# Sums per pair of tiles in the third edge stage of a four-layer graph network, with five fewer groups gathered ahead

## The chip, the cores and the metric

The kernel runs on one core of one Trainium2 chip. The metric is the device time of one launch in microseconds (us); lower is better. Five engines work side by side: PE (TensorE, the matrix engine), DVE (VectorE), ACT (ScalarE), POOL (GpSimd) and SP (SyncE). Here POOL almost only issues indirect DMAs (gathers and scatters of table rows), and SP issues the plain ones.

## What is computed

Four graph layers run one after another over 50,000 nodes of 128 floats and 25,000 edges sorted by `dst`. Each adds its result to `x`. The second edge stage belongs to layer L1, and the third, which the change is about, to layer L2:

```python
h = jnp.maximum(_layernorm(x, axis=-1), 0.0)
x = x + _L2_gnn_ref(h, edge_index, edge_weight1, ...)
# within it:
e_in = jnp.concatenate([h[row], h[col], edge_attr], axis=1)   # row = src, col = dst
m = jax.nn.silu(e_in @ eW1 + eb1)
m = jax.nn.silu(m @ eW2 + eb2)
agg = jax.ops.segment_sum(m, row, num_segments=h.shape[0])    # sums over edges of one src
n_in = jnp.concatenate([h, agg], axis=1)
out = jax.nn.silu(n_in @ nW1 + nb1) @ nW2 + nb2
```

The kernel multiplies each message by the lower part of `nW1` before it sums, so the table of sums of this layer has 256 columns.

## The kernel before

Nodes are worked on in 98 groups of 512 rows, edges in 49 groups of 512 (four tiles of 128 edges, J = 4). The stages follow one another with a barrier between two: `edges0`, `edges1_nodes1`, `edges2`, `nodes2`, `edges3`, `nodes3`. In the profiled execution they start at about 0, 903, 1847, 2701, 3210 and 3856 us.

**An edge stage.** POOL gathers the rows of the edges' source and, where needed, target nodes (line 738, one indirect DMA for a tile and side, so four or eight for a group). DVE and ACT normalize them, PE turns and maps them, and the messages of a group are summed per source node. A segment sum is made of two parts. Within a group, PE multiplies 128x128 blocks of an "equal" matrix (block (j, k) tells which edges of tile k have the source of an edge of tile j) with the messages (`sums_over_group`, line 919). It uses the ten blocks with k >= j. Only the first edge of the group with a given source scatters to its row of the table, the others to spare rows. The sums are then added to the table by a scatter with an add (line 752, four DMAs for a group). Two scatters of different groups may hit the same row, so `scatter(grp)` on POOL waits first until all scatters of earlier groups have landed (`s.scattered`), and then until the target rows (`s.to_ready`) and ACT's copy of the sums (`s.total_ready`, line 941) are there. Within a group the four DMAs go out without waiting for one another.

**Which rows are first.** For the source keys this is worked out once, in `edges0`, on DVE: `first_rows_in_steps` compares the keys over all ten blocks (line 832), ranks them, and keeps the row numbers in `src_row`. `known_rows` (line 886) copies them out again in `edges2` and `edges3`.

**Rows at hand.** `AHEAD` (line 1115) lists 32 groups, those below 42 whose number is not 3 modulo 4. Their target rows are gathered into `held_rows` at the end of `edges1_nodes1`, when POOL has no more edges (line 1542, four DMAs for a group), and POOL waits for them all before that stage ends. In `edges2` such a group needs four gathers and the other 17 need eight.

**The order in `edges2`.** On POOL, `pool_edges` issues gather(grp) and then scatter(grp - 4) for each grp. On the other engines, `in_turn` runs one turn for each group: in a turn PE does `turn` of group g + 1, `second_map` of g, `first_map` of g + 1, `third_map` of g and `sum_up` of g. DVE in a turn takes the moments of the group gathered last (g + 2, line 155), compares keys (`compare`, line 1804), adds the weight term (`add_weight`, line 1823), copies half of the messages (`message`, line 1832) and takes moments of node rows (line 1838). ACT normalizes (line 205), does the two silus (lines 1929, 1937), copies the other half of the messages (line 1945) and copies the sums out (line 941). Four slots of rows and four of sums are in use.

Of the kernel before, what the change touches and what calls it, by code (L numbers as in the profile page):

```python
# [12 lines left out]
P = 128  # L13
# [207 lines left out]
def build(nc, a, out):  # L221

    with ExitStack() as whole:
# [19 lines left out]
        g.src_row = keep("src_row", [P, ET])  # L243
        g.spare = keep("spare", [P, J])
# [473 lines left out]
def pool_edges(pool, s, g_, layer, used, lead=4, extra=0, held=()):  # L718
# [23 lines left out]
    def scatter(grp):  # L742
        if grp >= 1:
            pool.wait_ge(s.scattered, grp * (16 * J))
        else:
            all_zeroed(pool, g_, layer)
        pool.wait_ge(s.to_ready, grp + 1)
        pool.wait_ge(s.total_ready, grp + 1)
# [68 lines left out]
def first_rows_in_steps(dve, s, g_, across, w, chain, keep=None, into=None):  # L817
# [4 lines left out]
    def of_group(i, b):  # L822
# [7 lines left out]
        for j in range(J):  # L830
# [9 lines left out]
        chain.wait(dve, grp)  # L840
        chain.done(dve.scalar_tensor_tensor(out=w.row[:, :], in0=w.rank[:, :], scalar=1.5, in1=w.first[:, :],
# [5 lines left out]
        chain.wait(dve, grp)  # L847
        if keep is not None:
# [9 lines left out]
def first_rows(dve, s, g_, across, w, chain, keep=None):  # L858
    return whole(first_rows_in_steps(dve, s, g_, across, w, chain, keep))
# [10 lines left out]
ROW_STEPS = 5  # L870


def row_space(sb, junk=True):
    q = Parts()
    q.junk = sb("junk", [P, BLOCKS]) if junk else None
# [6 lines left out]
def known_rows(dve, s, g_):  # L882

    def of_group(i, b):
        total_free(dve, s, i, b)
        dve.tensor_scalar(s.to[:, total_slot(s, i, b), :], g_.src_row[:, bass.ds((RING * i + b) * J, J)], 0.0, None,
# [26 lines left out]
def sums_over_group(pe, s, b, to, messages):  # L913
# [3 lines left out]
    for j in range(J):  # L917
        for k in range(j, J):
            ins = pe.matmul(to(j), pairs(s.equal[:, b % 2, :], k)[:, j * P:(j + 1) * P], messages(k),  # L919
                            start=(k == j), stop=(k == J - 1))  # L920
    return ins
# [23 lines left out]
def edges0(nc, g, q):  # L945

    with ExitStack() as ctx:
# [21 lines left out]
        with nc.Block() as block:  # L969
# [18 lines left out]
            def _(dve):  # L988
                norm_chain, row_chain = Chain(norm_steps, NORM_STEPS), Chain(row_steps, ROW_STEPS)
# [36 lines left out]
                def clip(i, b):  # L1026
# [8 lines left out]
                    (3, first_rows(dve, s, g, across, r, row_chain, keep=g.src_row)), (3, clip),  # L1035
# [79 lines left out]
AHEAD = [grp for grp in range(42) if grp % 4 != 3]  # L1115
# [16 lines left out]
def edges1_nodes1(nc, g):  # L1132
# [6 lines left out]
    with ExitStack() as ctx:  # L1139
# [11 lines left out]
        featT = sb("featT", [17, GROUP])  # L1151
# [1455 lines left out]
```

## Time and profile before

| | |
|---|---|
| median of 3 runs | 4154.42 us (4154.11 to 4163.5) |
| the profiled execution: device time, and its span | 4155.98 us, 4154.3 us |
| mean granted TensorE clock | 0.862 |
| `edges2`: first gather, last gather, last scatter, first work of the next stage | 1847.40, 2628.39, 2689.21, 2701.00 us |
| busy shares of the span: PE, DVE, ACT, POOL | 75%, 69%, 52%, 65% |

Times in the trace count from the first instruction. A line of the timeline has the start, the duration, the engine, the line of the kernel and the operation, and in brackets how long the engine was idle before it and what it waited for. "issue" is an idle time without a releaser. POOL has 0.30 us of that before every indirect DMA, so a POOL that does nothing but issue them is busy only some 75 to 83% of the time.

### The profile page before, as it was taken

The numbers are of one execution on the slowest core, as the hardware profiler recorded it, in microseconds if no ns is written. First come the engines' busy times: TensorE is split into PE (matmuls) and PEld (weight loads), VectorE is DVE, ScalarE is ACT, GpSimd is POOL, SyncE is SP. The second block draws the span as 40 slices with busy tenths as digits, with TensorE's granted clock in tenths as the row PEclk, the third lists the DMA queues.
The fourth block names the chain that finished last, engine by engine and source line by source line (L and its number), as shares of the span: only waits on it lengthen the run. The fifth ranks groups of instructions, "written<-read, shape, count | busy, mean of one in ns | idle before, by whom it ended". The sixth has DMA issues, their size and how long they took to land. (4 is left out here: it accounts for less than half of the span.)

```text
span 4154.3 us, 68524 instructions
## 1 busy us (share of the span) xinstructions
PE 3104.2 (75%) x17971; PEld 2547.2 (61%) x17971; DVE 2853.2 (69%) x12349; ACT 2164.1 (52%) x4662; POOL 2716.5 (65%) x2270
## 2 busy tenths in 40 slices
PE   1553333337776899869999999799996788774899
PEld 1543333336665666646666666589996677664798
DVE  3876666459998999955555555456664788865577
ACT  1332222225555888855554455366664555542798
POOL 6777777867777555775666667523344788887443
PEclk9666666657777999989999999999998788986899
DMA  9444444467777889845666666577774233333786
GB/s 334 93 92 92 91 92 91 74 158 217 214 219 187 230 227 230 252 151 122 145 153 146 148 152 153 108 234 245 244 246 151 46 43 42 43 42 33 244 273 230
DMA packets 440752, 653.10 MB, mean 157 GB/s; under 512 B 75786, under 2 KB 229534, under 8 KB 439288
## 3 DMA queue, kind: packets, MB, share of 16 engines
q1 hardware_dynamic: 282344, 468.85, 34.8%
q0 software_dynamic: 156800, 154.58, 25.0%
q10 hardware_dynamic: 1296, 26.16, 1.5%
q8 instruction: 116, 1.90, 0.2%
q14 instruction: 196, 1.61, 0.1%
HBM read 364.71 MB, written 284.62 MB: 156 GB/s over the span
## 5 line engine op out<-in xcount | busy, mean ns | idle before, releaser
L752 POOL DMA_INDIRECT sums<-edges_total,edges_scatter_to x588 | 931.2, 1584 | 341.7 <-issue 182.4
L738 POOL DMA_INDIRECT edges_rows<-sums,src_index x588 | 576.8, 981 | 207.5 <-issue 173.2
L919 PE MATMUL edges_p_tail<-edges_msg,edges_equal 128*128 128x256 f32 (+1 forms) x1960 | 386.8, 362 | 85.8 <-DVE edges_equal L901 47.7
L919 PEld LDWEIGHTS edges_p_tail<-edges_msg,edges_equal 128*128 128x128 f32 x1960 | 346.5, 223 | 164.2 <-DVE edges_equal L901 71.3
L752 POOL DMA_INDIRECT sums<-held_rows,edges_scatter_to x196 | 323.6, 1651 | 178.1 <-DMA sums<-held_rows,edges_scatter_to 113.2
L155 DVE BATCH_NORM_STATS2 edges_stats<-edges_rows 128x6 f32<-128x128 f32 x852 | 190.2, 282 | 345.9 <-DMA edges_rows<-in_x,dst_index 255.3
L1047 PE MATMUL edges_p_turned<-ident,edges_rows 128*128 128x128 f32 x196 | 54.2, 431 | 481.3 <-ACT edges_rows L205 481.3
L2258 POOL DMA_INDIRECT dst_rows_ahead<-sums,dst_index x196 | 185.3, 946 | 326.8 <-SPq L2243 276.3
L205 ACT ACTIVATE edges_rows<-edges_rows,edges_shift,edges_rstd 128x128 f32<-128x128 f32 x852 | 341.8, 480 | 92.9 <-DMA x_src<-edges_rows 58.4
L1047 PEld LDWEIGHTS edges_p_turned<-ident,edges_rows 128*128 128x128 f32 x196 | 34.6, 214 | 490.6 <-ACT edges_rows L205 490.6
L1823 DVE SCALAR_TENSOR_TENSOR edges_m<-edges_weights_across,eW1w,edges_p_first 128x512 f32<-128x512 f32 x98 | 73.3, 747 | 263.0 <-PE edges_p_first L1867 263.0
L738 POOL DMA_INDIRECT edges_rows<-in_x,src_index x196 | 188.9, 964 | 72.5 <-issue 72.2
L2469 POOL TENSOR_TENSOR nodes_base<-nodes_x,decb 128x512 f32<-128x512 f32 x98 | 125.0, 1275 | 162.1 <-DVE nodes_done L2507 147.2
L919 PE MATMUL edges_banks<-edges_msg,edges_equal 128*128 128x128 f32 x980 | 181.6, 365 | 60.2 <-ACT edges_msg L1663 60.2
L738 POOL DMA_INDIRECT edges_rows<-in_x,dst_index x196 | 186.7, 952 | 59.7 <-issue 59.1
L919 PEld LDWEIGHTS edges_banks<-edges_msg,edges_equal 128*128 128x128 f32 x980 | 171.1, 273 | 77.6 <-ACT edges_msg L1663 77.6
L941 ACT ACTIVATE edges_total<-edges_p_tail 128x1024 f32<-128x1024 f32 (+1 forms) x98 | 79.1, 807 | 261.6 <-PE edges_p_tail L919 256.2
L1621 PE MATMUL edges_banks<-Wm,edges_equal 128*128 128x128 f32 x1568 | 215.1, 275 | 0.0
L2375 ACT ACTIVATE nodes_mid<-nodes_p_mid,nb 128x512 f32<-128x512 f32 x196 | 123.9, 683 | 154.6 <-PE nodes_p_mid L2326 154.6
L919 PE MATMUL edges_p_tot<-edges_msg,edges_equal 128*128 128x129 f32 x980 | 197.5, 389 | 6.4 <-DVE edges_equal L901 6.4
L919 PEld LDWEIGHTS edges_p_tot<-edges_msg,edges_equal 128*128 128x128 f32 x980 | 196.9, 308 | 6.6 <-issue 6.6
L1721 ACT ACTIVATE edges_equal<-edges_banks,c,s 128x512 f32<-128x512 f32 x196 | 152.3, 778 | 88.9 <-PE edges_banks L1605 86.8
(311 smaller groups left out, 9041.5 us busy)
## 6 DMA issues: line engine op xcount, KB each, us to landing
sums<-zeros SPq DMA_DIRECT2D x192, 264.0 KB
nodes_x<-sums SPq DMA_DIRECT2D x196, 256.0 KB, 2.9
nodes_t<-sums SPq DMA_DIRECT2D x98, 512.0 KB, 3.6
sums<-late_first_zeros ACTq DMA_DIRECT2D x9, 2838.0 KB, 36.3
sums<-zeros SPq DMA_DIRECT2D x192, 133.0 KB
sums<-zeros SPq DMA_DIRECT2D x192, 132.0 KB
edges_t<-sums SPq DMA_DIRECT2D x98, 258.0 KB, 4.4
nodes_t<-sums SPq DMA_DIRECT2D x98, 258.0 KB, 3.0
```

Source lines behind the costliest of these rows:

```text
L155: ins = dve.bn_stats(stats[:, k, :], x)
L205: ins = act.activation(x, x, ACT.Relu, bias=w.shift[:, k:k + 1], scale=w.rstd[:, k:k + 1])
L738: pool.indirect_dma_start(rows[:, grp % s.ring, j, :], None, of[:, :], bass.IndirectOffsetOnAxis(ap=index[:, grp * J + j:grp * J + j + 1], ...
L752: pool.indirect_dma_start(table[:, :], bass.IndirectOffsetOnAxis(ap=s.to[:, at, j:j + 1], axis=0), s.total[:, at, j, :], None, compute_op= ...
L919: ins = pe.matmul(to(j), pairs(s.equal[:, b % 2, :], k)[:, j * P:(j + 1) * P], messages(k), start=(k == j), stop=(k == J - 1))
L941: act.activation(to, of, ACT.Copy).then_inc(s.total_ready, 1)
L1047: ins = pe.transpose(turned[:, 0, j * P:(j + 1) * P], s.rows[1][:, row_slot(s, i, b), j, :], g.ident[:, :])
L1621: ins = pe.matmul(to, mid[:, b % 2, f, j * P:(j + 1) * P], g.Wm2[:, f, :], start=(f == 0 and not with_x1), stop=(f == 1))
L1721: act.activation(mid[:, b % 2, f, :], p_map[:, 2 * (b % 2) + f, :], ACT.Relu, bias=g.c1[:, f:f + 1], scale=g.s1[:, f:f + 1]).then_inc(mid_ ...
L2258: pool.indirect_dma_start(g.ahead[:, t, :], None, g.X[3][:, :], bass.IndirectOffsetOnAxis(ap=g.dst_index[:, t:t + 1], axis=0)).then_inc(g. ...
L2375: act.activation(mid[:, b % 2, f, :], p_mid[:, f, :], ACT.Silu, bias=g.nb1[:, f:f + 1]).then_inc(mid_ready, 1)
L2469: pool.tensor_tensor(base[:, b, :, :], x[:, b, :, :], g.decb[:, :, :], ALU.add).then_inc(base_ready, 1)
```

## The change

Three things change, and nothing else.

1. **Pairs in `edges2`.** In the groups that are not in `AHEAD` the sums run over a pair of tiles instead of the four: `sums_over_pairs` uses six blocks where `sums_over_group` uses ten, and `compare` makes only those six. Each pair then has its own first rows, and an edge of the second pair may scatter to the row that one of the first pair has scattered to. So `scatter(grp, lo, hi)` issues the two DMAs of a pair, and waits for the pair before it to have landed. The gathers of the group that is four later are issued in two parts, one ahead of each pair's scatter.
2. **The pairs' rows.** `edges0` works out a second set of first rows, `pair_row`, with five more short DVE instructions for each of the 49 groups.
3. **Fewer groups at hand.** `AHEAD` goes from 42 to 36: groups 36, 37, 38, 40 and 41 leave it. 27 groups are left in it, and 22 groups (3, 7, ..., 35 and 36 to 48) gather eight and are summed by pairs.

To make room in SBUF, the tile `row_stats` of the node part now lies in the space of `featT`.

```diff
-def pool_edges(pool, s, g_, layer, used, lead=4, extra=0, held=()):
+def pool_edges(pool, s, g_, layer, used, lead=4, extra=0, held=(), by_pairs=False):
...
+    def scatter(grp, lo=0, hi=J):
+        if grp >= 1 or lo > 0:
+            pool.wait_ge(s.scattered, 16 * (grp * J + lo))
...
+        if lo == 0:
+            pool.wait_ge(s.to_ready, grp + 1)
+            pool.wait_ge(s.total_ready, grp + 1)
         settle()
         at = grp % s.totals
-        for j in range(J):
+        for j in range(lo, hi):
...
+    if by_pairs:
+        for grp in range(EDGE_GROUPS + lead):
+            whole = grp - lead in held
+            for lo in (0, 2):
+                if grp < EDGE_GROUPS:
+                    gather(grp, lo, lo + 2)
+                if grp >= lead and not whole:
+                    scatter(grp - lead, lo, lo + 2)
+            if grp >= lead and whole:
+                scatter(grp - lead)
+        pool.wait_ge(s.scattered, 16 * J * EDGE_GROUPS)
+        return
...
+        if keep_pairs is not None:
+            for k, n in ((2, 1), (3, 2)):
+                ins = dve.scalar_tensor_tensor(out=w.pair_junk[:, (k - 2) * P:(k - 2 + n) * P],
+                                               in0=across[:, 0, 2 * P:(2 + n) * P], scalar=s.key[:, b % 2, k:k + 1],
+                                               in1=g_.before[:, GROUP - n * P:GROUP], op0=ALU.is_equal, op1=ALU.mult,
+                                               accum_out=w.pair_rank[:, k - 2:k - 1])
+            chain.done(ins)
...
+            chain.done(dve.scalar_tensor_tensor(out=w.pair_first[:, :], in0=w.pair_rank[:, :], scalar=1.5,
+                                                in1=w.first[:, 2:4], op0=ALU.is_lt, op1=ALU.mult))
...
+            dve.tensor_scalar(keep_pairs[:, grp * J:grp * J + 2], w.row[:, 0:2], 0.0, None, ALU.add)
+            dve.tensor_tensor(keep_pairs[:, grp * J + 2:grp * J + 4], w.pair_first[:, :], g_.spare[:, 2:4], ALU.add)
...
+def sums_over_pairs(pe, s, b, to, messages):
+    for j in range(J):
+        last = j // 2 * 2 + 1
+        for k in range(j, last + 1):
+            ins = pe.matmul(to(j), pair_block(s.equal[:, b % 2, :], j, k), messages(k), start=(k == j),
+                            stop=(k == last))
...
-AHEAD = [grp for grp in range(42) if grp % 4 != 3]
+AHEAD = [grp for grp in range(36) if grp % 4 != 3]
...
-                pool_edges(pool, s, g, 2, used=(h_turned,), held=AHEAD)
+                pool_edges(pool, s, g, 2, used=(h_turned,), held=AHEAD, by_pairs=True)
...
+                    for k in range(J):
+                        lo = k // 2 * 2
+                        ins = dve.tensor_scalar(pair_block(s.equal[:, b % 2, :], lo, k, k + 1 - lo),
+                                                across[:, b, lo * P:(k + 1) * P], s.key[:, b % 2, k:k + 1], None,
+                                                ALU.is_equal)
...
+                    sums = sums_over_group if grp in AHEAD else sums_over_pairs
```

**POOL in `edges2`, from the scatter of group 33 to that of group 35.** `edges_rows` are gathered rows, and `sums` is the table. Before:

```order
L752 DMA sums<-edges_total,edges_scatter_to 50688x256 x4
L738 DMA edges_rows<-sums,src_index 128x128 x4
L752 DMA sums<-edges_total,edges_scatter_to 50688x256 x4
L738 DMA edges_rows<-sums,src_index 128x128 x4
L752 DMA sums<-edges_total,edges_scatter_to 50688x256 x4
```

With the change, from the scatter of group 34 to that of group 35:

```order
L754 DMA sums<-edges_total,edges_scatter_to 50688x256 x4
L739 DMA edges_rows<-sums,src_index 128x128
L739 DMA edges_rows<-sums,dst_index 128x128
L739 DMA edges_rows<-sums,src_index 128x128
L739 DMA edges_rows<-sums,dst_index 128x128
L754 DMA sums<-edges_total,edges_scatter_to 50688x256 x2
L739 DMA edges_rows<-sums,src_index 128x128
L739 DMA edges_rows<-sums,dst_index 128x128
L739 DMA edges_rows<-sums,src_index 128x128
L739 DMA edges_rows<-sums,dst_index 128x128
L754 DMA sums<-edges_total,edges_scatter_to 50688x256 x2
```

The gathers between two scatters go from four to eight (group 38 has left `AHEAD`), and the last scatter is cut in two with four gathers ahead of each half.

**PE in `edges2`, the last maps and the sum of group 3.** Before:

```order
L1889 MATMUL edges_p_tail<-nW1b,edges_m 128x256 x8
L919 MATMUL edges_p_tail<-edges_msg,edges_equal 128x256 x10
L1857 MATMUL edges_p_turned<-ident,edges_rows 128x128 x4
```

With the change:

```order
L1950 MATMUL edges_p_tail<-nW1b,edges_m 128x256 x8
L971 MATMUL edges_p_tail<-edges_msg,edges_equal 128x256 x6
L1918 MATMUL edges_p_turned<-ident,edges_rows 128x128 x4
```

Ten products become six, at the same place between the third map and the next group's turn.

## Rows read from the trace of the kernel before

**Rows 1.** Busy time by stretch (columns in the first row): edges1, edges2, edges3.
```profile
core 0: us, PE busy (x) PEld busy (x) DVE busy (x) ACT busy (x) POOL busy (x), PEclk, DMA share, GB/s
...
1100.00:1200.00 100.00, 75.67 (x447) 65.84 (x448) 91.55 (x427) 52.44 (x125) 79.58 (x68) 0.78 0.76 217
...
2200.00:2300.00 100.00, 94.79 (x362) 63.75 (x360) 57.85 (x289) 50.13 (x97) 69.73 (x57) 1.00 0.67 150
...
3400.00:3500.00 100.00, 80.36 (x514) 70.38 (x513) 83.04 (x490) 53.96 (x126) 80.80 (x64) 0.86 0.34 43
```

**Rows 2.** Timeline of PE in edges2: one sum, and the turn after it.
```profile
2234.12 4.55 PE L919 MATMUL edges_p_tail<-edges_msg,edges_equal 128*128 128x256 f32 x20 [0.78 <-ACT edges_msg L1945]
2238.51 1.04 PE L1857 MATMUL edges_p_turned<-ident,edges_rows 128*128 128x128 f32 x8
```

**Rows 3.** Timeline of POOL in edges2: four-gather groups, then eight-gather groups.
```profile
2224.14 1.62 POOL L752 DMA_INDIRECT sums<-edges_total,edges_scatter_to  x1 [2.98 <-ACT edges_total L941]
...
2231.67 1.02 POOL L738 DMA_INDIRECT edges_rows<-sums,src_index  x1 [0.30 <-issue]
...
2240.67 1.62 POOL L752 DMA_INDIRECT sums<-edges_total,edges_scatter_to  x1 [4.20 <-ACT edges_total L941]
...
2531.11 1.02 POOL L738 DMA_INDIRECT edges_rows<-sums,src_index  x1 [0.30 <-issue]
...
2548.77 1.02 POOL L738 DMA_INDIRECT edges_rows<-sums,src_index  x1 [0.30 <-issue]
```

**Rows 4.** Timeline of POOL in edges2: scatters of groups 31 and 32, and the end.
```profile
2407.12 1.63 POOL L752 DMA_INDIRECT sums<-edges_total,edges_scatter_to  x1 [0.30 <-issue]
...
2422.49 1.62 POOL L752 DMA_INDIRECT sums<-edges_total,edges_scatter_to  x1 [3.02 <-ACT edges_total L941]
...
2628.39 0.94 POOL L738 DMA_INDIRECT edges_rows<-sums,dst_index  x1 [0.30 <-issue]
...
2640.00 1.55 POOL L752 DMA_INDIRECT sums<-edges_total,edges_scatter_to  x1 [3.13 <-DMA sums<-edges_total,edges_scatter_to]
...
2653.85 1.55 POOL L752 DMA_INDIRECT sums<-edges_total,edges_scatter_to  x1 [6.73 <-ACT edges_total L941]
...
2683.64 1.55 POOL L752 DMA_INDIRECT sums<-edges_total,edges_scatter_to  x1 [6.14 <-ACT edges_total L941]
```

**Rows 5.** Timeline of ACT in a turn, and of DVE at the last gathered group.
```profile
2233.38 0.60 ACT L1945 ACTIVATE edges_msg<-edges_p_tail 128x512 f32<-128x512 f32 x1 [1.90 <-PE edges_p_tail L1889]
...
2632.76 1.65 DVE L155 BATCH_NORM_STATS2 edges_stats<-edges_rows 128x6 f32<-128x128 f32 x8 [2.04 <-DMA edges_rows<-sums,dst_index]
...
2641.54 0.75 DVE L1823 SCALAR_TENSOR_TENSOR edges_m<-edges_weights_across,eW1w,edges_p_first 128x512 f32<-128x512 f32 x1 [2.55 <-PE edges_p_first L1867]
```

**Rows 6.** End of nodes1: last held gather and next stage, then SP's last event and waits.
```profile
1841.49 0.94 POOL L1542 DMA_INDIRECT held_rows<-sums,dst_index  x1 [0.30 <-issue]
1846.71 0.33 SPq L322 DMA_DIRECT2D sums<-zeros  x1
...
L1521 SPq EVENT_SEMAPHORE  x98: 17/17/28, 1362.2 to 1834.9; - x98
...
SPq L1452 <- PEq L1452: 10.7, 1, 10.7
```

**Rows 7.** edges0: DVE's ranking by shape, then the last scatter and the end of DVE.
```profile
L832 DVE SCALAR_TENSOR_TENSOR edges_junk<-edges_p_across,edges_key,before 128x256 f32<-128x256 f32 x49 | 23.5, 479 | 0.0
...
L849 DVE TENSOR_SCALAR src_row<-edges_row 128x4 f32<-128x4 f32 x49 | 9.4, 192 | 1.7
...
885.84 1.59 POOL L752 DMA_INDIRECT sums<-edges_total,edges_scatter_to  x1 [3.08 <-ACT edges_total L941]
...
899.05 0.25 DVE L638 CAST sums_needed<-edges_p_rest 1x98 int32<-1x98 f32 x1 [0.42 <-PE edges_p_rest L560]
903.31 0.35 SPq L1465 DMA_DIRECT2D edges_x_rows<-x_src  x1
```

**Rows 8.** Waits of POOL from 904 to 1672 (edges1): total us, times, longest.
```profile
POOL sums L752 <- DMA sums<-held_rows,edges_scatter_to: 113.2, 29, 5.0
```

More of the change, by code:

```diff
@@ L814, in pairs, with first_rows_in_steps @@
     return t[:, at:at + (j + 1) * P]
-def first_rows_in_steps(dve, s, g_, across, w, chain, keep=None, into=None):
+def first_rows_in_steps(dve, s, g_, across, w, chain, keep=None, into=None, keep_pairs=None):
     def of_group(i, b):
@@ L855, in first_rows_in_steps, with first_rows @@
     return of_group
-def first_rows(dve, s, g_, across, w, chain, keep=None):
-    return whole(first_rows_in_steps(dve, s, g_, across, w, chain, keep))
+def first_rows(dve, s, g_, across, w, chain, keep, keep_pairs):
+    return whole(first_rows_in_steps(dve, s, g_, across, w, chain, keep, None, keep_pairs))
 def whole(work):
@@ L870 @@
 ROW_STEPS = 5
+PAIR_STEPS = 2
 def row_space(sb, junk=True):
     q = Parts()
-    q.junk = sb("junk", [P, BLOCKS]) if junk else None
+    if junk:
+        q.junk = sb("junk", [P, BLOCKS])
+        q.pair_junk = sb("pair_junk", [P, 3 * P])
+        q.pair_rank = sb("pair_rank", [P, 2])
+        q.pair_first = sb("pair_first", [P, 2])
     q.rank = sb("rank", [P, J])
@@ L879, in row_space, with known_rows @@
     return q
-def known_rows(dve, s, g_):
+def known_rows(dve, s, by_group, by_pair=None):
     def of_group(i, b):
         total_free(dve, s, i, b)
-        dve.tensor_scalar(s.to[:, total_slot(s, i, b), :], g_.src_row[:, bass.ds((RING * i + b) * J, J)], 0.0, None,
+        rows = by_group if by_pair is None or RING * i + b in AHEAD else by_pair
+        dve.tensor_scalar(s.to[:, total_slot(s, i, b), :], rows[:, bass.ds((RING * i + b) * J, J)], 0.0, None,
                           ALU.add).then_inc(s.to_ready, 1)
@@ L1802, in compare @@
                         dve.wait_ge(s.summed, grp - 1)
-                    for j in range(J):
-                        ins = dve.tensor_scalar(pairs(s.equal[:, b % 2, :], j), across[:, b, 0:(j + 1) * P],
-                                                s.key[:, b % 2, j:j + 1], None, ALU.is_equal)
+                    if grp in AHEAD:
+                        for j in range(J):
+                            ins = dve.tensor_scalar(pairs(s.equal[:, b % 2, :], j), across[:, b, 0:(j + 1) * P],
+                                                    s.key[:, b % 2, j:j + 1], None, ALU.is_equal)
+                        ins.then_inc(s.equal_ready, 1)
+                        return
+                    for k in range(J):
[3 more added lines that the diff above has]
+                                                ALU.is_equal)
                     ins.then_inc(s.equal_ready, 1)
@@ L1899, in sum_up @@
                     pe.wait_ge(msg_odd, grp + 1)
-                    sums_over_group(pe, s, b, lambda j: tail[:, j // 2, (j % 2) * 256:(j % 2 + 1) * 256],
+                    sums = sums_over_group if grp in AHEAD else sums_over_pairs
+                    sums(pe, s, b, lambda j: tail[:, j // 2, (j % 2) * 256:(j % 2 + 1) * 256],
                                     lambda j: msg[:, j, :]).then_inc(s.summed, 1)
```

25 lines of the change are left out of this document (14 added, 11 removed).

## The prediction, made before the run

> **What bounds the kernel now.** I read the busy times by stretch first, then the timelines of PE and POOL inside `edges2`, then the ends of the stages. In the middle of `edges2` PE is busy 95% at a granted clock of 1.00, and POOL is busy 70 of 100 us with 57 issues [rows 1]. Each issue carries 0.30 us in front of it, so POOL is taken for 87 of 100 us. POOL still waits for ACT's copy of the sums, that is for PE: its scatters come 16.53 us apart (2224.14 to 2240.67), and 4.20 of that is a wait [rows 3]. So a turn of PE, 16.53 us, is the pace. What POOL needs for a four-gather group is 7.5 of scatters (2224.14 to 2231.67) and 5.1 of gathers, 12.6 us. For an eight-gather group it is 17.66 us (2531.11 to 2548.77) [rows 3]. That is more than a turn of PE. One such group among four is made up for by the other three, but from group 42 on there are only such groups. The change makes PE's turn shorter and POOL's row of long groups longer, so the question is where POOL takes over.
>
> At the end of `nodes1` another bound shows: the last gather of held rows is issued at 1841.49, while SP, the last of the others, has its last event at 1834.9 and then waits 10.7 us for the barrier [rows 6]. POOL alone holds the stage open.
>
> **PE's turn in a pair group.** Ten products of a sum, 20 instructions of PE, take 4.39 us from their start to the next turn's first work (2234.12 to 2238.51) [rows 2]. Four products less are 4.39 x 0.4 = 1.75 us, and the turn is 14.8 us. The wait of 0.78 for ACT's half of the messages stays. DVE and ACT have room for the shorter turn: ACT idles 1.90 us before it copies the messages [rows 5], more than 1.75, and DVE makes four blocks less. I take 1.75 for each pair group that PE paces.
>
> **Up to group 31.** Groups 3, 7, ..., 31 are eight pair groups, 8 x 1.75 = 14.0 us. In an eight-gather group the second half of the gathers now stands behind a scatter that waits for ACT. It ends some 6 us later than before relative to PE, and the rows are needed only two turns later, so I cost it at nothing; POOL needs 3 x 12.6 + 17.8 = 55.6 us for four groups where PE needs 3 x 16.53 + 14.8 = 64.4.
>
> **From there POOL paces.** The scatter of group 32 waited for ACT until 2422.49 [rows 4], so the sums of 31 were free at 2422.49 - 16.53 = 2405.96; now it is 14.0 earlier, 2391.96, counted from the same start of the stage. From this scatter on POOL has no more waits: pair, four gathers, pair is 3.8 + 5.1 + 3.8 = 12.7, to 2404.7. Groups 36, 37, 38 gather eight and scatter a whole group, 3 x 17.66 = 53.0, to 2457.7. Then every group is a pair group with eight gathers, and one more change between gathers and scatters costs about 0.15 us (a first gather takes 1.02 against 0.94, a first scatter 1.62 against 1.55 [rows 3, 4]): 9 x 17.8 = 160.2, and 5.1 + 3.8 + 5.1 = 14.0 to the end of the last gather, 2631.9. Before it ended at 2628.39 + 0.94 = 2629.3 [rows 4]. So POOL gives back all of the 14.0 and 2.6 more, since it has 20 more gathers here (20 x 1.25 = 25 us), which PE's pace had covered in part.
>
> **The end of `edges2`.** From the last gather's end to DVE's moments it is 3.4 us (2632.76), and the sums of group 46 ended at about 2651.9, 2.0 before their scatter at 2653.85 [rows 4, 5]. These 19.1 us held 2.55 of idle time on DVE and 1.90 on ACT [rows 5], so the bare chain is 14.7, and 12.9 with a short sum. Now: 2631.9 + 3.4 + 12.9 = 2648.2, which is 3.7 earlier than before. Two more short sums bring 3.5, so sum 48 is 7.2 earlier. The last scatters have no gathers between them any more, and POOL waits 3.13 for a landing [rows 4]. A group in two pairs is then 3.4 + 3.13 + 3.4 + 3.13 = 13.1 us, against 13.3 - 1.75 = 11.5 for the last turn (it was 13.3, from 2653.85 + 16.53 = 2670.38 to 2683.64), 1.5 more, and the last group has a second landing, 3.13 - 0.30 = 2.8. The stage is 7.2 - 4.3 = 2.9 us shorter. If the chain has 2 us less of spare time it is 1; if it all fits better, 6.
>
> **`nodes1`.** 20 gathers at 1.25 us are gone from POOL's row, 25 us, so it ends at about 1817 instead of 1842. SP at 1834.9 is then last. Of its 10.7 us of wait I leave 1 to 3 us for the barrier itself (after DVE's end at 899.30 the next stage started at 903.31 [rows 7]), and take 9.0; the ends are 7.7 and 10.7 [rows 6]. In the rest of `nodes1` nobody waits for POOL.
>
> **`edges0`.** For each group there are two more comparisons, of 128 and 256 columns, and three operations on two columns. The 256 wide one is 0.48 and a small copy 0.19 [rows 7], so the ends are 0.9 (they overlap by half) and 1.5 us; I take 0.95. POOL paces this stage and DVE waits for it, so 47 of the groups cost nothing. If that cover were gone it would be 47 x 0.95 = 45 us. After the last gather two groups' ranks lie in the chain to the last scatter at 885.84, which waited for ACT [rows 7], and to DVE's last work at 899.05: + 1.9, at most 3.0, at least 0.9.
>
> **The sum.** 1.9 - 9.0 - 2.9 = -10.0 us. The profiled execution took 4155.98, 1.6 over the median of the runs, 4154.42, and I carry the difference over to the median: **4144.4, say 4144.5 us**, 0.24% less. About 0.3%, 12.5 us, is what a measurement of this kernel can tell from no change, so this is "the same", on the fast side.
>
> **Rival 1, slower: landings come late.** Each pair's scatter waits for the one before it, with four gathers, 5.1 us and 0.30 of issue, between. Without gathers the wait here is 3.13 [rows 4], so it is covered. But in `edges1`, with DMA busy 0.76 against 0.67 [rows 1], POOL's longest wait for a landing was 5.0 and the mean 3.9 [rows 8]. Where landings take longer than the cover, every us over it is paid twice a group in the ten POOL-paced pair groups, 20 us. It turns the sum from 0.5 us over the cover on. One us over gives +10 us, 4164. For it: the pair scatters have gathers queued with them. Against: even the longest wait of `edges1`, 5.0 + 0.3, would just fit. Chance 0.12.
>
> **Rival 2, slower: PE's clock falls in the last 13 groups.** PE has there 14.0 us of work at 2.4 GHz in 17.8, 79%. In `edges3` it is busy 80% and was granted 0.86, in `edges1` 76% and 0.78 [rows 1]; in `edges2` up to now 1.00. At 0.86 the work is 14.0 / 0.86 + 0.8 = 17.1 us, still under 17.8, and only the chain at the end gets 2 or 3 us longer: 4147. From 0.82 on it is over POOL's pace, and at 0.78 it is 18.7, + 0.9 for each of ten groups: some 4156. Chance that it costs 5 us or more: 0.08.
> The Trainium skill, "TensorE: Matmul & The Clock Gate", Part 1, says that the default state is the slow clock and that activity releases it, which speaks against a change that gives PE idle time. By that rule the result would be the one just worked out, 4147 to 4156; rows 1 agree as far as a less busy PE had a lower granted clock.
>
> **Rival 3, faster.** The stage end of `nodes1` gives its whole 10.7, the chain at the end of `edges2` fits better (-6), and `edges0` costs 0.9: -15.8, 4138.6. Nothing in the trace excludes it. Chance 0.17.
>
> **Rival 4: the short sums don't shorten the turn,** since DVE or ACT takes PE's place at once. Then PE's pace holds to group 38, `edges2` gets 2 us longer by the added gathers at POOL's end and 4.3 by the last pairs, and the whole is 1.9 - 9.0 + 6.3 = -0.8: 4153.6. Against: the idle times of ACT and DVE. Chance 0.05.
>
> **How the numbers follow.** The forecast has 0.58. Faster by over 0.3%: rival 3 and a tenth of the forecast's width, 0.25. Slower by over 0.3% (4167): the far part of rivals 1 and 2, 0.09. The rest, 0.66, is within 0.3%. The range goes from 4137 to 4160: it takes in rival 3's end, rivals 2 and 4, and the near part of rival 1.
>
> **What would show it.** Right: POOL's first scatters of groups 32 to 44 without a wait for ACT, 17.8 us apart; DVE waiting for gathered rows in these groups; `edges1_nodes1` ending some 9 us earlier with SP last; turns of 14.8 us in pair groups up to 31. Wrong: waits of POOL on scatters' landings between gathers (rival 1); a granted clock under 0.82 from group 38 on (rival 2); turns of 16.5 us in groups 3, 7, 11 (rival 4). The forecast fails most easily on the balance in `edges2`, where two terms of 14 and 17 us stand against each other.

## The result, and the profile after

The changed kernel took 4152.24 us (median of 15 runs, 4145.61 to 4155.44). The kernel before took 4162.22 us on the same chips (15 runs, 4154.11 to 4170.7), 7.8 us more than the median of the three runs from which the forecast started. The ratio is 0.998, with a 95% interval from 0.9973 to 0.9987: some 8 us less. A second set of runs of the same two kernels gave 0.9981 (0.9972 to 0.9989). That is the same within 0.3%, as forecast, but the interval is only 0.07% wide on each side, so the gain is real. The profiled execution took 4152.88 us, with a span of 4150.6.

The stages, in us, from the profiles. Those of the experiments are told further down, and stand here so that all can be compared. A stage ends where the first DMA of the next one starts on SP. The ratio is to runs of the kernel before made beside those of each kernel; their medians were 4162.22, 4158.85, 4163.97 and 4159.01 us, so medians from different sets are not to be compared.

| kernel | edges0 | edges1_nodes1 | edges2 | nodes2, edges3 | nodes3 | ratio to before |
|---|---|---|---|---|---|---|
| before | 903.3 | 943.4 | 854.3 | 1154.7 | 298.6 | 1 |
| before, again | 904.2 | 936.5 | 856.4 | 1151.9 | 297.4 | 0.9996 |
| changed | 909.9 | 936.1 | 856.5 | 1150.0 | 298.2 | 0.998 |
| changed, again | 908.5 | 935.8 | 855.7 | 1152.3 | 298.1 | 0.9981 |
| rows only | 909.5 | 939.8 | 856.3 | 1151.8 | 297.3 | 1.001 |
| 27 held, no pairs | 906.1 | 933.1 | 857.8 | 1151.8 | 297.2 | 0.9973 |
| pairs, 32 held | 908.2 | 953.2 | 842.1 | 1152.6 | 298.8 | 0.9983 |
| rows where used | 909.0 | 932.5 | 854.9 | 1153.1 | 297.3 | 0.9973 |
| last four whole | 905.7 | 935.2 | 855.5 | 1150.4 | 298.4 | 0.9969 |
| pairs to group 35 | 912.8 | 936.0 | 849.8 | 1151.8 | 299.8 | 0.9969 |
| pairs to group 31, 29 held | 906.4 | 931.9 | 840.0 | 1151.9 | 300.3 | 0.9942 |
| held groups spread, pairs | 907.4 | 937.0 | 818.3 | 1151.7 | 297.2 | 0.9886 |
| held groups spread, no pairs | 903.0 | 936.5 | 853.4 | 1155.3 | 298.5 | 0.9977 |

**PE's turn.** In the timeline of DVE after the change, the copies of the messages are one turn apart. They answer to [rows 2]:

```profile
2386.28 0.69 DVE L1893 COPY edges_msg<-edges_p_tail 128x512 f32<-128x512 f32 x1 [0.98 <-PE edges_p_tail L1950]
...
2401.08 0.69 DVE L1893 COPY edges_msg<-edges_p_tail 128x512 f32<-128x512 f32 x1 [0.98 <-PE edges_p_tail L1950]
...
2417.61 0.69 DVE L1893 COPY edges_msg<-edges_p_tail 128x512 f32<-128x512 f32 x1 [0.98 <-PE edges_p_tail L1950]
```

The turn with the short sum of group 31 is 14.80 us, the one after it 16.53. So it is after groups 3, 7, ..., 35, nine times, 15.6 us in all.

**POOL takes over.** In the timeline of POOL, the scatters of group 31 wait for the last time; above them stand the two things they need, row numbers from DVE and sums from ACT. They answer to [rows 4]:

```profile
2360.52 0.16 DVE L920 TENSOR_SCALAR edges_scatter_to<-pair_row 128x4 int32<-128x4 f32 x1
...
2391.61 1.03 ACT L993 ACTIVATE edges_total<-edges_p_tail 128x1024 f32<-128x1024 f32 x1 [3.01 <-PE edges_p_tail L971]
...
2394.28 1.62 POOL L754 DMA_INDIRECT sums<-edges_total,edges_scatter_to  x1 [3.16 <-DVE edges_scatter_to L920]
```

The row numbers are there 33 us ahead of the scatter, and the sums at 2392.64. The bracket names a later write of row numbers, the one that ends at 2393.62, but that one reads `src_row` and is for group 33, which is held; a pair group takes its rows from `pair_row`. So POOL waited for ACT, and started 1.64 us after ACT's copy, where 0.93 is the usual distance; why stays open. From here on POOL paces. Further on in the same timeline, one pair group of POOL, from one first scatter to the next:

```profile
2482.96 1.63 POOL L754 DMA_INDIRECT sums<-edges_total,edges_scatter_to  x1 [0.30 <-issue]
...
2492.11 1.63 POOL L754 DMA_INDIRECT sums<-edges_total,edges_scatter_to  x1 [0.52 <-issue]
...
2501.05 1.63 POOL L754 DMA_INDIRECT sums<-edges_total,edges_scatter_to  x1 [0.30 <-issue]
```

That is 18.1 us. The group before it, with no wait over 0.31, took 17.9 (2465.05 to 2482.96). And the last pairs of the stage, which have no gathers between them:

```profile
2644.09 1.57 POOL L754 DMA_INDIRECT sums<-edges_total,edges_scatter_to  x1 [3.62 <-issue]
...
2651.45 1.55 POOL L754 DMA_INDIRECT sums<-edges_total,edges_scatter_to  x1 [3.92 <-DMA sums<-edges_total,edges_scatter_to]
...
2657.89 1.55 POOL L754 DMA_INDIRECT sums<-edges_total,edges_scatter_to  x1 [3.02 <-DMA sums<-edges_total,edges_scatter_to]
2665.13 1.55 POOL L754 DMA_INDIRECT sums<-edges_total,edges_scatter_to  x1 [3.83 <-DMA sums<-edges_total,edges_scatter_to]
```

Each pair waits 3.0 to 3.9 us for the landing of the one before. Busy times by stretch, middle and tail of `edges2`, answer to [rows 1]:

```profile
2200.00:2300.00 100.00, 95.33 (x360) 63.34 (x358) 58.74 (x289) 50.75 (x98) 70.72 (x57) 1.00 0.68 153
2480.00:2620.00 140.00, 116.86 (x406) 76.45 (x405) 69.32 (x355) 66.17 (x128) 109.80 (x94) 0.93 0.67 149
```

In the tail PE is busy 83%, at a granted clock of 0.93, and POOL 78%, or 138 of 140 us with 0.30 in front of each of its 94 issues.

**The end of nodes1** answers to [rows 6]:

```profile
1818.82 0.95 POOL L1595 DMA_INDIRECT held_rows<-sums,dst_index  x1 [0.30 <-issue]
...
1842.05 0.69 DVE L1498 TENSOR_TENSOR edges_x_rows<-edges_banks,c 128x512 f32<-128x512 f32 x1 [2.00 <-PE edges_banks L1674]
...
1846.71 0.94 POOL L739 DMA_INDIRECT edges_rows<-sums,src_index  x1 [26.95 <-POOLq L665]
```

POOL is done at 1819.77 and waits 26.95 us. DVE and SP's stores are last, and 4.0 us after DVE's last start the next stage begins. **edges0** answers to [rows 7]:

```profile
102.49 0.16 DVE L880 CAST edges_scatter_to<-edges_row 128x4 int32<-128x4 f32 x1
...
110.65 0.60 ACT L993 ACTIVATE edges_total<-edges_p_tot 128x516 f32<-128x516 f32 x1 [6.90 <-PE edges_p_tot L953]
...
122.33 1.62 POOL L754 DMA_INDIRECT sums<-edges_total,edges_scatter_to  x1 [4.93 <-DMA sums<-edges_total,edges_scatter_to]
...
892.38 1.59 POOL L754 DMA_INDIRECT sums<-edges_total,edges_scatter_to  x1 [5.34 <-ACT edges_total L993]
```

The last group's scatter waits 5.34 for ACT instead of 3.08. In the second group POOL now waits 4.93; in the profile of before the same scatter stood at 117.79 with 0.69. Its row numbers and its sums, the two lines above it, are there at 102.65 and 111.25, so it waits for neither of them but for the landing of the first group's scatters.

### The profile page after: what moved, and what is told of

It reads as the page before. It is cut to its first block and busy times, and to the rows that moved or that the text cites. A ratio compares the mean times of both kernels' runs of the same rounds, so it can differ in the third digit from the quotient of the medians.

```text
span 4150.6 us, 68517 instructions
## 1 busy us (share of the span) xinstructions
PE 3080.6 (74%) x17795; PEld 2525.5 (61%) x17795; DVE 2886.7 (70%) x12692; ACT 2165.4 (52%) x4662; POOL 2720.1 (66%) x2270
## 5 line engine op out<-in xcount | busy, mean ns | idle before, releaser
L953 PEld LDWEIGHTS edges_p_tail<-edges_msg,edges_equal 128*128 128x128 f32 x1520 | 267.6, 236 | 134.7 <-DVE edges_equal L935 78.1
L953 PE MATMUL edges_p_tail<-edges_msg,edges_equal 128*128 128x129 f32 (+1 forms) x1520 | 292.1, 360 | 76.3 <-DVE edges_equal L935 55.3
L953 PE MATMUL edges_p_tot<-edges_msg,edges_equal 128*128 128x129 f32 x980 | 206.5, 402 | 7.3 <-issue 7.3
```

## The experiments

The theory, formed from these two profiles: the gain is the end of `nodes1`; in `edges2` the pairs save PE's time, but POOL gives it back because it has 20 more gathers to issue there and because a pair group costs it a second landing. The rivals: the pairs carry the gain; the differences are variation; the rows for pairs are what is lost.

**1. The changed kernel again.** No edit.

> The changed kernel, unaltered, profiled a second time, to see which of its differences by stage come back. Theory A (the differences are the change's own): edges0 ends at 909 to 911 us (909.93 in the first profile, 903.31 before), POOL's scatter near 122 us waits about 4.9 us again, edges1_nodes1 is 935 to 937 us long, edges2 856 to 857 us. Theory B (they are variation from one execution to the next): the end of edges0 or the length of edges2 moves by 3 us or more between the two profiles of the same kernel. Time: 10 us under the kernel before in either case.

Measured: ratio 0.9981 (0.9972 to 0.9989). `edges0` 908.5, the scatter near 122 us waited 4.86, `edges1_nodes1` 935.8, `edges2` 855.7. What differs from the first profile is 1.4 us in `edges0` and where in `edges2` the time lies: its first messages came 37.9 us after its start instead of 39.9, and its landings in the tail waited longer, up to 1.43. The stages are theory A's, within 1 us; the time is 8 us under the kernel before and not 10.

**2. The kernel before again.** No edit.

> The kernel before, unaltered, profiled a second time, since its first profile is the yardstick of every stage. Theory A (its edges0 and edges1_nodes1 in the first profile were on the short side): edges0 ends at 905 to 908 us instead of 903.31, edges1_nodes1 is anywhere from 938 to 955 us long, since POOL closes it and its landings in edges1 vary, edges2 854 to 856.5 us. Theory B (the first profile is typical): 903 to 904, 943 to 944.5, 854.3. Ratio 1 in either case.

Measured: ratio 0.9996 (0.9985 to 1.0007), `edges0` 904.2, `edges1_nodes1` 936.5, `edges2` 856.4. Its `edges1_nodes1` was 6.9 us shorter than in the first profile of the same kernel, below what theory A gave. `edges0` differed by 0.9 only, which is theory B's side. So the stage that POOL closes varies between executions, and a gain there can't be read from two profiles. The two profiled executions of before (4155.98 and 4148.18 us) both lie on the low side of its runs.

**3. The rows alone.** The pair rows are worked out in `edges0`, and nobody reads them.

```
-AHEAD = [grp for grp in range(36) if grp % 4 != 3]
+AHEAD = [grp for grp in range(42) if grp % 4 != 3]
...
-pool_edges(pool, s, g, 2, used=(h_turned,), held=AHEAD, by_pairs=True)
+pool_edges(pool, s, g, 2, used=(h_turned,), held=AHEAD, by_pairs=False)
...
-                    if grp in AHEAD:
+                    if grp < EDGE_GROUPS:
...
-known_rows(dve, s, g.src_row, g.pair_row)
+known_rows(dve, s, g.src_row)
...
-sums = sums_over_group if grp in AHEAD else sums_over_pairs
+sums = sums_over_group
```

> Only the added rows for pairs are worked out in edges0; held groups, sums and scatters are those of the kernel before, and nobody reads the rows. Theory A (DVE paces the first groups of edges0, so the added work is paid three or four times there and twice more at the end): edges0 is 6.6 us longer than before, 909.9, the whole 6 to 7 us longer. Theory B (the forecast: all but the last two groups are covered by POOL): edges0 1.9 us longer, the whole 2 us longer. Theory C (the 6.6 us are not the rows' at all): no difference.

Measured: ratio 1.001 (0.9997 to 1.0022), `edges0` 909.5: the waits are 5.26 in the first groups and 5.01 at the end. The stage shows theory A's number, but not its cause: the scatter in the second group waited for a landing here too, with its row numbers there at 102.02 and its sums at 110.35 us. The whole can't tell A from B, since its interval reaches from -1 to +9 us.

**4. 27 held groups and nothing else.**

```
-AHEAD = [grp for grp in range(42) if grp % 4 != 3]
+AHEAD = [grp for grp in range(36) if grp % 4 != 3]
```

> The kernel before with 27 held groups instead of 32 and nothing else: whole sums, whole scatters, no rows for pairs. Theory A (most of the measured gain is the end of nodes1, and POOL has most of the 20 added gathers' room in edges2): edges1_nodes1 7 to 10 us shorter, edges2 2 to 4 us longer, since PE paces it at 16.53 us to group 36 and POOL at 17.66 us from there, the whole 4 to 8 us shorter: most of what the full change gives. Theory B (the short sums carry the gain): the 20 gathers, 25 us, come through in edges2 by more than half, and the kernel is slower than before by 3 us or more.

Measured: ratio 0.9973 (0.9963 to 0.9982), a median of 4147.83 us. This one line gives at least as much as the whole change, which took 4151.88 in the runs made beside it. `edges1_nodes1` is 933.1, `edges2` 857.8, only 1.4 to 3.6 us more than in the two profiles of before. (POOL's DRAIN at the end of the stage, told further down, is 2.3 us shorter here, which hides as much of their cost.) DVE's copies show why the 20 gathers cost so little:

```profile
2605.19 0.69 DVE L1832 COPY edges_msg<-edges_p_tail 128x512 f32<-128x512 f32 x1 [0.36 <-PE edges_p_tail L1889]
...
2622.41 0.68 DVE L1832 COPY edges_msg<-edges_p_tail 128x512 f32<-128x512 f32 x1
...
2641.44 0.68 DVE L1832 COPY edges_msg<-edges_p_tail 128x512 f32<-128x512 f32 x1
2659.77 0.69 DVE L1832 COPY edges_msg<-edges_p_tail 128x512 f32<-128x512 f32 x1 [0.98 <-PE edges_p_tail L1889]
```

PE keeps its 16.53 us up to the copy of group 44 at 2605.19; the rows that POOL had gathered ahead last that long, and only three turns are longer (17.2, 19.0, 18.3). Theory B, that the short sums carry the gain, falls.

**5. Pairs, with 32 held groups as before.**

```
-AHEAD = [grp for grp in range(36) if grp % 4 != 3]
+AHEAD = [grp for grp in range(42) if grp % 4 != 3]
```

> The changed kernel with the held groups of before (32, up to group 41) and with pairs in the other 17 groups. Theory A (in the changed kernel POOL gives back what PE saves, because it has 20 more gathers to issue in edges2): with these gathers back in nodes1, edges2 is 12 to 15 us shorter than before, edges0 6.6 longer, edges1_nodes1 as before, the whole 5 to 9 us shorter than before. Theory B (the pairs' scatters themselves, with their landings, cost what the sums save): edges2 is no shorter than before, and the whole 4 to 8 us longer than before.

Measured: ratio 0.9983 (0.9971 to 0.9996). `edges2` is 842.1, 12.2 to 14.3 us shorter than in the two profiles of before: theory A. The edit takes two things away at once, the 20 gathers and the pairs of groups 36, 37, 38, 40 and 41; experiment 8 takes away pairs alone. But `edges1_nodes1` was 953.2 in the profiled execution, with the same 32 held groups:

```profile
1678.85 1.55 POOL L754 DMA_INDIRECT sums<-held_rows,edges_scatter_to  x1 [0.30 <-issue]
...
1684.61 1.32 POOL L1595 DMA_INDIRECT held_rows<-sums,dst_index  x1 [4.21 <-issue]
...
1856.29 0.94 POOL L1595 DMA_INDIRECT held_rows<-sums,dst_index  x1 [0.30 <-issue]
```

The last scatter of `edges1` starts 770.6 us after the stage's start; it was 762.0 in the first profile of before. From there the last of the 128 held gathers starts 177.4 us later (176.2 to 178.6 in the other three profiles with 32 held groups), and POOL closes the stage late.

**6. Rows only where they are used** (22 groups; the other 27 leave out the two comparisons, the extra row and the copies).

```
+        paired = keep_pairs is not None and grp in PAIRED
...
-        if keep_pairs is not None:
+        if paired:
             for k, n in ((2, 1), (3, 2)):
...
+PAIRED = [grp for grp in range(EDGE_GROUPS) if grp not in AHEAD]
```

> The changed kernel with the rows for pairs worked out in edges0 only for the 22 groups that use them: of the first groups that is group 3 alone, of the last four all. Everything else is as in the changed kernel. Theory A (two groups' rows, 2 us, are paid at the end of edges0, and some 2 us more in its first groups, where DVE's chain is behind): the scatter near 120 us waits 1 to 3.5 us instead of 4.9, the last one again 4.5 to 5.3 for ACT, edges0 ends at 906 to 907.5 us, the whole is 2 us shorter than the changed kernel. Theory B (the wait near 120 us is for the landing of the first scatter and has nothing to do with the rows): it stays anywhere from 1 to 5 us, and the whole is the changed kernel's within 1 us.

Measured: ratio 0.9973 (0.9962 to 0.9984), median 4149.28 us. That is 3 us more gain than the changed kernel's, with intervals that overlap; `edges0` 909.0 with waits of 4.30 and 5.33. The time may have moved as A said, the wait and the stage did not. Undecided in this run, and taken up below.

**7. The last four groups whole.**

```
+PAIRED = [grp for grp in range(EDGE_GROUPS) if grp not in AHEAD and grp < 45]
...
-            whole = grp - lead in held
+            whole = grp - lead not in by_pairs
```

Sums, comparisons and rows ask for PAIRED in the same way.

> The changed kernel with whole sums and whole scatters in the last four groups, 45 to 48, whose scatters have no gathers between them. Theory A (each pair there waits 3.1 us for the landing of the one before): from DVE's copy of messages 48 to the next stage 24 to 27 us instead of 30.4, and 3 to 5 us later copies by the longer sums of 45 to 47: edges2 0 to 2 us shorter, the whole the same within 2 us. Theory B (what makes edges2 long is POOL's pace from group 36 to 44, not the last four): the same prediction for the sum, but DVE's copies 37 to 45 still 18 us apart. If the end shrinks by more than 5 us, the pairs' landings at the end were the larger part of what was lost.

Measured: ratio 0.9969 (0.9958 to 0.998), median 4149.84. From copy 48 to the next stage it is 24.3 us instead of 30.6, and copy 48 came 5.4 us later: `edges2` 855.5, no shorter than in the changed kernel. Copies 37 to 45 are still 17 to 19 us apart. The loss at the end and the gain of the last sums cancel, as both theories had it.

**8. Pairs only where PE paces.** Groups 3, 7, ..., 35 in pairs, the thirteen from 36 on whole; gathers, held groups and `edges0` as in the changed kernel.

```
+PAIRED = [grp for grp in range(EDGE_GROUPS) if grp not in AHEAD and grp < 36]
```

> The changed kernel with pairs only in the nine groups 3, 7, ..., 35 that PE paces; groups 36 to 48, which POOL paces, are whole in sums and scatters. The gathers and their order, the held groups and edges0 are those of the changed kernel. Theory A (in POOL's stretch a pair group costs more than a whole one: a second wait for a landing, and no use for PE's saved time): DVE's copies 37 to 46 some 17.7 us apart instead of 18.1 to 18.8, from copy 48 to the next stage 24 to 26 us instead of 30.4, the three last sums 5 us longer: edges2 3 to 7 us shorter than in the changed kernel. Theory B (pairs are worth having there too): edges2 as long or longer, by up to 5 us.

Measured: ratio 0.9969 (0.9959 to 0.998), median 4148.03. `edges2` is 849.8, 6.7 and 5.9 us shorter than in the changed kernel's two profiles: theory A. The ten turns from copy 36 to copy 46 take 174.4 us instead of 179.7 in the changed kernel. At the end, POOL:

```profile
2642.89 1.55 POOL L754 DMA_INDIRECT sums<-edges_total,edges_scatter_to  x1 [3.11 <-DMA sums<-edges_total,edges_scatter_to]
...
2653.36 1.55 POOL L754 DMA_INDIRECT sums<-edges_total,edges_scatter_to  x1 [3.34 <-ACT edges_total L993]
...
2669.89 1.55 POOL L754 DMA_INDIRECT sums<-edges_total,edges_scatter_to  x1 [9.39 <-ACT edges_total L993]
...
2683.15 1.94 POOL L754 DMA_INDIRECT sums<-edges_total,edges_scatter_to  x1 [6.14 <-ACT edges_total L993]
```

With whole groups POOL waits for ACT again and each landing lies under the turn. Fewer products in this stretch bought nothing and cost a landing each.

**9. Pairs to group 31, 29 held, rows where used.** Held up to group 37; PAIRED is `grp not in AHEAD and 3 < grp < 32`.

> Pairs only in groups 7, 11, ..., 31, where PE sets the pace, 29 held groups (up to group 37), rows for pairs only where they are used; every later group in whole sums and whole scatters. Theory A (pairs help where PE paces and cost where POOL does): edges0 as before, edges1_nodes1 10 us shorter than before, edges2 8 to 12 us shorter than before, the whole 18 to 24 us shorter than before, ratio 0.995. Theory B (gains of short sums are given back later whatever the tail looks like, since POOL's total is fixed): edges2 2 to 4 us longer than before as with 27 held groups and no pairs, the whole 6 to 10 us shorter.

Measured: ratio 0.9942 (0.9924 to 0.9959), median 4135.75: theory A, with more gain than it gave. `edges2` is 840.0, 14.3 to 16.4 us shorter than before instead of 8 to 12, and of DVE's copies from group 36 to 47 every one is 16.53 after the one before. The two groups of gathers that went back to `nodes1` cost nothing there (931.9).

**10. The held groups spread.** If POOL gives back what PE saves because its long groups come in a row, they should alternate with short ones.

```
-AHEAD = [grp for grp in range(36) if grp % 4 != 3]
+AHEAD = [0, 1, 2] + [grp for grp in range(4, 45) if grp % 2 == 0]
+PAIRED = [grp for grp in range(EDGE_GROUPS) if grp not in AHEAD and 3 < grp < 46]
```

> The held groups are spread: 0, 1, 2 and then every second group up to 44, 24 in all; the 21 groups 5, 7, ..., 45 are in pairs, the rest whole. Two groups then need 12.6 + 17.8 = 30.4 us of POOL and 16.5 + 14.8 = 31.3 us of PE, so PE should pace edges2 nearly to its end. Theory A (POOL's gathers piled up behind group 36 are what gave the gain back): DVE's copies alternate 16.5 and 14.8 us, edges2 is 28 to 36 us shorter than before, edges1_nodes1 10 us shorter, the whole 36 to 45 us shorter, ratio 0.990. Theory B (the landings of pairs' scatters, with waits of 0.5 to 1.4 us in each such group, take POOL over PE's pace even here): copies 32 us or more apart for two groups, edges2 15 to 25 us shorter, the whole 25 to 33. Theory C (PE's clock falls as it idles more): a granted clock under 0.95 in the middle of edges2.

Measured: ratio 0.9886 (0.9867 to 0.9905), median 4113.47 us, some 47 us less than before. `edges2` is 818.3, 36.0 to 38.1 us shorter. DVE's copies:

```profile
2450.96 0.69 DVE L1898 COPY edges_msg<-edges_p_tail 128x512 f32<-128x512 f32 x1 [0.98 <-PE edges_p_tail L1955]
...
2467.49 0.69 DVE L1898 COPY edges_msg<-edges_p_tail 128x512 f32<-128x512 f32 x1 [0.98 <-PE edges_p_tail L1955]
...
2482.29 0.69 DVE L1898 COPY edges_msg<-edges_p_tail 128x512 f32<-128x512 f32 x1 [0.98 <-PE edges_p_tail L1955]
...
2498.82 0.69 DVE L1898 COPY edges_msg<-edges_p_tail 128x512 f32<-128x512 f32 x1 [0.98 <-PE edges_p_tail L1955]
```

16.53 and 14.80 in turn, up to the end: theory A. Theory B falls although its waits are there: in the middle of the stage POOL's scatters waited up to 2.1 us for landings, and the slack of 0.9 us per two groups and the rows gathered ahead took them in. Busy times by stretch, in the middle and near the end:

```profile
2300.00:2400.00 100.00, 95.33 (x361) 62.83 (x360) 60.19 (x298) 52.64 (x101) 78.56 (x65) 1.00 0.73 162
2450.00:2600.00 150.00, 142.22 (x544) 95.31 (x543) 89.35 (x438) 77.71 (x150) 117.44 (x98) 1.00 0.70 155
```

PE stays busy 95% at a clock of 1.00, so theory C falls too. Holding a late group has a price in `nodes1`, since its target rows are written late. POOL's timeline there, the gathers of groups 42 and 44:

```profile
1804.72 1.00 POOL L1600 DMA_INDIRECT held_rows<-sums,dst_index  x1 [6.71 <-SPq L1579]
...
1826.09 0.94 POOL L1600 DMA_INDIRECT held_rows<-sums,dst_index  x1 [16.37 <-SPq L1579]
```

It waits 16.37 us for the store. POOL's last instruction of the stage, a DRAIN of 7.90 us, then ends at 1843.22, 1.5 us after SP was done, and so POOL closes the stage again.

**11. Spread, without pairs.** The same held groups in the kernel before.

> The kernel before with the 24 held groups of the spread order (0, 1, 2 and every second one up to 44) and nothing else: no pairs anywhere. Theory A (it takes both: pairs give PE's time back, spreading keeps POOL from eating it): edges2 as in the kernel before, 854 to 857 us, PE pacing at 16.53 us to the end, edges1_nodes1 8 to 10 us shorter, the whole 8 to 12 us shorter than before and 30 to 36 us longer than the spread kernel with pairs. Theory B (the spreading itself is what made that kernel fast): edges2 10 us or more shorter than before.

Measured: ratio 0.9977 (0.9968 to 0.9986), median 4149.73. `edges2` is 853.4, as in the kernel before: theory A. So the spreading alone is worth 1 to 3 us in `edges2`, and the pairs, once the long groups are spread, 35.1: nearly the whole of what 21 short sums save on PE, 21 x 1.73 = 36.3.

## Why the prediction was right or wrong

**The time and the sum.** The forecast was 10.0 us less, 0.24%. The two ratios say 0.20% and 0.19%, 8 us. The time of 4144.5 us was 7.7 too low, since its base, the median of three runs, was 7.8 under that of fifteen; the range held it. That 0.3% is about what can be told from no change was wrong: with 15 runs of each, 0.07% could be. Two terms failed: in `edges2` POOL's pace and the end of the stage, and in `edges0` a part of the cost. The sum is closer than its terms, and that is luck: `edges0` and `edges2` each cost 3 us more than forecast. The means of the stages below add up to 4.9 - 8.3 + 0 = -3.4 us, and the runs say -8, between -5 and -11. The rest is not located by stage. It is most likely in `edges1_nodes1`, which varies by 17 us with 32 held groups, and of which there are four profiles; the argument for that is given there.

**edges0, forecast +1.9, at least 0.9, at most 3.0: too little.** With rows in all groups it ended at 909.9, 908.5, 909.5, 908.2, 905.7 and 912.8, without any at 903.3, 904.2, 906.1 and 903.0: in the mean 4.9 us more. The end behaved as forecast: the last scatter's wait for ACT is 4.5 to 5.6 with the last groups' rows and 2.8 to 3.6 without, 2.0 more in the mean. The term missed a wait in the second group. Its scatter, at 118 to 125 us, waited 2.8 to 7.6 with rows in every group, and 0.3 to 3.8 without any in the first ones, except 4.30 in experiment 6. The means are 4.9 and 2.6. The wait is not for DVE, as the theory of experiment 3 had it: in all thirteen profiles the row numbers were there at least 17.9 us before this scatter and the sums at least 9.5, and where POOL waited, the last thing to come was the landing of the first group's scatters, issued at 99.8 to 100.2 us in every profile. So the step "POOL paces this stage and DVE waits for it" held here, and the forecast was short by a landing. The two sets overlap; whether the added work lengthens that landing, or it is variation, stays open.

**nodes1, forecast -9.0, between 7.7 and 10.7: right, with more behind it.** With at most 29 held groups the stage took 931.9 to 937.0 us in nine profiles, in the mean 934.9. With 32 it took 943.4, 936.5, 939.8 and 953.2, in the mean 943.2. SP and DVE are last, as forecast. The forecast took the end of the stage for fixed. It is not: the last scatter of `edges1` started from 751.5 to 771.7 us into the stage in thirteen profiles, in the mean 762, because the landings that POOL waits for there vary [rows 8]. With 32 held groups 178 us up to the last held gather and 5 us of stage change follow, which by these thirteen profiles would be 945 in the mean, 10 us over the other. With 27, POOL is done early even where its landings are late, and the variation no longer reaches the end. It is seen in the runs too: 15 of before spread over 16.6 us, 15 of the changed kernel over 9.8; of the experiments with 12 runs, the two with 32 held groups (3 and 5) spread over 18.2 and 17.4, the three with 27 (1, 4 and 6) over 10.4, 10.5 and 8.0.

**edges2, forecast -2.9: it was 0.** The mean of before, of the rows-only kernel and of before again is 855.7; that of the changed kernel's two profiles and of experiment 6 is 855.7 too. Point by point:

- The turn of 14.8 us in pair groups: right to 0.02 us (14.80, nine times).
- POOL takes over at group 31 or 32: right. The scatter was 3.0 us later, counted from the stage's start, than the forecast's 2391.96. Of that 2.1 is a slower start of the stage, which is variation (the first copy comes 37.5 to 40.0 us after the start, 39.6 in one profile of before), and 0.7 is that POOL started 1.64 us after ACT's copy. It does so at groups 13, 19, 25 and 31 of the changed kernel, and at 13, 25 and 37 of the kernel before (1.59 to 1.64 in all), and 0.93 after it at the others that wait for ACT, up to group 44. What it waits for in these groups stays open; the forecast did not look at it.
- "9 x 17.8": the first step that failed. The bare group was 17.9, but in six scatters of the first profile POOL waited 0.52 to 0.79 us, 2.1 over the 0.30 of issue in all, and in the second one six waits made 3.1 over it. This is rival 1, which was put at 0.12 for a cost that turns the sum. It came in a small form: the landing took up to 1.1 us more than its cover of 5.1 + 0.3 in these two profiles (and 1.8 more in experiment 10), where "even the longest wait of `edges1`, 5.0 + 0.3, would just fit". The last gather ended 790.4 us into the stage, and not 785.2.
- The end, "7.2 - 4.3": the second step that failed. Sum 48 was copied out 832.0 us into the stage, and 837.2 in the three profiles with 32 held groups and no pairs: 5.2 us sooner, not 7.2. Behind it the stage went on for 24.1 us instead of 18.5, 5.6 more and not 4.3. The forecast had POOL level with the sums at group 46 and 1.5 us late at 48; it was 5.4 us later there (6.4 and 6.1 after ACT's copy, 0.89 before), since the pairs from 45 on each waited for a landing. The second landing in group 48 cost 2.7, near the forecast 2.8. What took 2.5 of these 8.1 us back is something that the forecast had left out, a DRAIN instruction of POOL between its last scatter and the barrier. Its lines, before and after, have the length in ns and the start in us:

```profile
L1763 POOLq DRAIN  x1: 6914/6914/6914, 2693.2 to 2693.2; - x1
...
L1816 POOLq DRAIN  x1: 4464/4464/4464, 2697.1 to 2697.1; - x1
```

It is the same to 0.01 us in both profiles of the kernel before and in both of the changed one, so it goes with the program and is not variation: 6.91 in experiment 3 too, 4.46 in 6 and 7, 4.63 in 4, 8 and 9, 7.81 in 5, 5.85 and 5.93 in 10 and 11. What sets it stays open. Without it the changed kernel's `edges2` would have been some 2.5 us longer than before.

**What the prediction did not ask.** It set 14.0 us of PE against the added gathers, but never priced those gathers without the pairs. Experiment 4 did: 27 held groups alone lengthen `edges2` by some 2 us (4 without the shorter DRAIN), so there the pairs of the changed kernel earn 2 us, and in `edges0` they cost 2 at the end, besides the 3 whose cause is open. The gain of the change is that POOL no longer closes `nodes1`. The large loss is in the order: POOL's long groups stood in a row from 36 on, where PE's saving cannot be used. With pairs up to group 35 alone (experiment 8) `edges2` is 8.0 us shorter than with none (experiment 4), half of PE's 15.6; the thirteen pair groups behind them cost 6.

**The rivals.** Rival 2, the clock: 0.93 in the tail (0.91 in the second profile), over the 0.82 from which it would have cost 5 us, and it cost nothing that shows, since POOL paces there; the last turn was 11.53, 1.73 under before's 13.26. The clock was 0.93 where PE was busy 83%, and 1.00 where it was busy 95%. That agrees with the rule that the prediction took from the Trainium skill, "TensorE: Matmul & The Clock Gate", Part 1, that activity releases the slow clock; here it decided nothing. Rival 3 came in neither `edges0` nor the end of `edges2`. Rival 4 fell at the first pair turn.

## What to carry to other kernels

When an engine that is not yet the bound takes over partway through a stage, what the first one saves before that point is only as much as the second one has in slack: price each half of a change against both rows of work. Where one engine's long and short items can be ordered freely, alternate them so that each few groups balance; here the same kind of saving was worth 2 us with the long groups in a row and 35 us with them spread. And of a stage that ends with a barrier, ask which engine would close it if its waits were some per cent longer, not only which one does in the profile.

## What was not expected of the hardware

- The landing of two scatters took 3.0 to 3.9 us with POOL idle, and up to 6.5 (5.1 + 1.43, the changed kernel's second profile) and 7.2 (5.1 + 2.08, experiment 10) with four gathers issued behind them.
- The same work of POOL in `edges1` ended up to 20 us apart between executions, and most of that is waits for landings (105.4 us in sum in the second profile of before, whose last scatter started 752.8 us into the stage, 117.0 in experiment 5, where it was 770.6), while PE's turns in `edges2` kept 16.53 us to 0.02.
- At the start of `edges2` PE is at its slower clock (1.2 GHz): a pair of maps takes 2.07 instead of 1.02. In the changed kernel's first profile the next three took 1.92, 1.91 and 1.41, in its second the next 1.51 and then 1.02, with a granted clock of 0.56 and 0.63 over the 10 us there: 1 to 2 us of the whole.
